# Causal scores of an attention and expert kernel: diagonal blocks split at 64 columns, nine masks per step, and the scatter of finished rows listed one tile later

## The chip, the cores and the metric

The kernel runs on one core of a Trainium2 chip. A core has five engines that run their own instruction streams and meet at semaphores: TensorE (PE in the rows, its weight loads PEld), VectorE (DVE), ScalarE (ACT), GpSimd (POOL) and SyncE (SP), which here issues plain DMAs. The metric is the device time of one execution in microseconds (us), before: 915.88, the median of three runs (915.38 to 918.72).

## The reference

The input x has shape 16 x 512 x 128. It is normalised over its last axis, and the result goes through an attention and through a mixture of experts; both are added to x.

```python
xn = _layernorm(x, axis=-1)
q, k, v = xn @ w_q, xn @ w_k, xn @ w_v           # 16 heads of 8, 4 key/value heads, then rms norm and rope on q, k
scores = einsum('bqhd,bkhd->bhqk', q, k) / sqrt(8)
scores = tanh(scores / 50.0) * 50.0
scores = where(causal, scores, -inf)             # a query sees keys up to its own position
y = einsum('bhqk,bkhd->bqhd', softmax(scores), v)
attn = y.reshape(B, S, 128) @ w_o
# experts: the 2 of 8 with the highest logit, each relu(xn @ W1 + b1) @ W2 + b2, weighted, + xn, layer norm
x = x + attn + ffn
```

## The kernel before

**Attention.** The 16 batches times 4 key/value heads make 64 steps. A step has 4 query heads (REP) and 4 blocks of 128 keys (T). Scores are computed transposed: keys lie on the 128 partitions, queries along the columns. Block i of the keys is needed only by queries from i*128 on, so its matmul has 512, 384, 256 or 128 columns; that is 1280 columns for a head and 5120 for a step. They are packed into five slots of 1024 columns (SLOT, SLOTS; the dictionary PLACE says where), each a pair of PSUM banks, `ps_score0` and `ps_score1` in turn. `scores` (L697) fills a slot on TensorE: the contraction is over 64 rows (q and k split into bf16 parts), so heads of even and odd number use the upper and the lower half of the array. `tanh` (L623) takes a whole slot from PSUM to `probs` in SBUF, and `exp` (L631) runs in place over slots 0 and 1 (unit 0) and then over slots 2 to 4 (unit 1). `mask` on GpSimd (L573) zeroes what lies below the diagonal in each 128 x 128 diagonal block, two instructions for unit 0 and three for unit 1 (MASKS is 5). `pv` (L712) multiplies by the values in fp32, with the 32 columns of `v_aug` of each head in its own quarter of the array; it waits for all masks of the step, and is in two halves (key block 0, then blocks 1 to 3). Around that run the parts for the next and the last batch: layer norm, transposes, q/k/v products, rms norm and rope, the split into bf16 parts, and the output projection.

**Experts.** Each token is sent to two experts. Its row is scattered into `rows_in` by an indirect DMA on GpSimd (L596, `scatter`), sorted by expert, in three parts of the batches (PARTS). The sorted rows are worked off in tiles of 128, one per "slot" of the order (a word that this code uses twice; below it is called a tile). For tile s, `slot(s)` loads rows and weights (SyncE), transposes the rows (L829), multiplies by W1 for tile s-2 (L847, relu at L657), and by W2 for tile s-4 (L835). VectorE adds bias and residue (L1171, L1175), and GpSimd sends the rows of tile s-4 to `rows_out` by an indirect DMA (L604). The buffers of loaded rows are a ring of X_RING = 9, those of results a ring of O_RING = 4; a load of rows (L450) waits for the store of the tile whose buffer it takes, and the load of W2 (L472) for the result of tile s-4.

**Order.** One list, ORDER, is made when the program is built (`make_order`). It is written by hand for each step (`attention_step`), with the tiles and the scatters spread over the steps by tables (SLOT_STEPS, SCATTER_STEPS). Every engine walks the same list and issues its share, so each engine works strictly in this order.

## Time and profile before

| | |
|---|---|
| median of three runs | 915.88 us |
| profiled execution | 912.72 us, of which the span (first to last instruction) 911.0 us |
| mean granted TensorE clock | 0.943 |
| TensorE busy | 754.6 us (83%), 7024 matmul records |
| ScalarE busy | 758.2 us (83%) |
| VectorE busy | 704.3 us (77%) |
| GpSimd busy | 474.6 us (52%) |

In a row, "L623" is line 623 of the kernel, `out<-in` the tiles written and read, and `xN` the number of instructions. An fp32 matmul leaves two records. The ends of matmuls in the profile are modelled, so the distance from the start of one group to the start of the next says more than its length. Idle time stands in front of the instruction that ended it, with the name of what it waited for. A share of busy time is a mean over the whole run; this program has stretches of very different kinds, so the rows below are mostly of single stretches.

### The profile page before, as it was taken

The page shows a single profiled execution, that of the slowest core. Times are in us where ns is not written, and L with a number is a line of the kernel's source. Part 1 is how long each engine was busy: PE and PEld are TensorE (multiplying, and loading weights), DVE is VectorE, ACT ScalarE, POOL GpSimd, SP SyncE. Part 2 cuts the span into 40 slices and gives each one's busy share as a digit, 9 for nine tenths or more (in the row PEclk, how much of TensorE's full clock was granted, in tenths as well). Part 3 has the DMA queues.
Part 4 walks back from the last instruction along what each step waited for, and adds up shares of the span by engine and source line. Part 5 has one row for each costly group of instructions (what it writes and reads, how often), then busy time and mean ns, then how long its engine had stood idle before and what let it go on. Part 6 is the DMA issues. An engine that isn't in the chain of part 4 may idle for free.

```text
span 911.0 us, 20706 instructions
## 1 busy us (share of the span) xinstructions
PE 754.6 (83%) x7024; PEld 525.9 (58%) x7024; DVE 704.3 (77%) x2067; ACT 758.2 (83%) x1068; POOL 474.6 (52%) x629
## 2 busy tenths in 40 slices
PE   2766489888798779998899898899999898995665
PEld 2623156656565557776677676667767576662322
DVE  7799868868467576687977889686667879969985
ACT  3397678678798769898899999999999899898692
POOL 1048833458888874343466767656444544434131
PEclk9998799899999989999999999999999999998776
DMA  5992143435555556655576757776667676762111
GB/s 161 355 303 79 36 125 93 127 107 163 157 157 157 147 153 186 180 148 160 169 200 204 218 174 216 196 197 202 184 189 227 185 202 183 221 187 77 36 48 57
DMA packets 110521, 149.51 MB, mean 164 GB/s; under 512 B 15745, under 2 KB 60929, under 8 KB 110417
## 3 DMA queue, kind: packets, MB, share of 16 engines
q1 hardware_dynamic: 101552, 129.95, 50.3%
q0 software_dynamic: 8864, 18.24, 5.6%
q8 instruction: 57, 0.93, 0.4%
q14 instruction: 48, 0.39, 0.1%
HBM read 115.68 MB, written 37.19 MB: 168 GB/s over the span
## 4 chain that ended last, share of the span: by engine, by line
PE 30%; DVE 23%; POOL 18%; ACT 17%; issue 7%; DMA 3%; SPq 1%; POOLq 0%; DVEq 0%
POOL rows_in L596 10%; ACT probs L623 7%; PE ps_y L712 7%; ACT probs L631 6%; PE ps_hid L847 5%; PE ps_misc L835 5%; POOL probs L573 5%; ACT hT L657 3%; PE ps_score L697 3%; POOL rows_out L604 3%; PE ps_misc L772 2%; PE ps_misc L720 2%; PE ps_misc L792 2%; PE ps_misc L829 1%; DVE xn_half L1218 1%
## 5 line engine op out<-in xcount | busy, mean ns | idle before, releaser
L623 ACT ACTIVATE probs<-ps_score 128x1024 f32<-128x1024 f32 x320 | 322.9, 1056 | 51.1 <-PE ps_score L697 50.9
L573 POOL TENSOR_SCALAR_AFFINE_SELECT probs<-probs 128x512 f32<-128x512 f32 (+1 forms) x320 | 182.7, 595 | 242.9 <-ACT probs L631 242.1
L631 ACT ACTIVATE probs<-probs 128x2048 f32<-128x2048 f32 (+1 forms) x128 | 302.7, 2365 | 2.0
L604 POOL DMA_INDIRECT rows_out<-o_row,xs x149 | 153.6, 1031 | 134.6 <-DVE o_row L1175 111.2
L657 ACT ACTIVATE hT<-ps_hid,w_t 128x128 f32<-128x128 f32 x596 | 173.3, 397 | 60.4 <-PE ps_hid L847 59.9
L712 PE MATMUL ps_y<-probs,v_aug 128*32 128x512 f32 (+3 forms) x2048 | 178.7, 470 | 25.7 <-POOL probs L573 25.4
L847 PE MATMUL ps_hid<-xsT,w_t 128*128 128x128 f32 x1192 | 163.9, 282 | 11.0 <-DMA w_t<-w_b 9.9
L835 PE MATMUL ps_misc<-w_t,hT 128*128 128x128 f32 x1192 | 163.9, 282 | 5.1 <-DVE o_row L1171 3.9
L835 PEld LDWEIGHTS ps_misc<-w_t,hT 128*128 128x128 f32 x1192 | 156.0, 203 | 6.5 <-DVE o_row L1171 4.4
L847 PEld LDWEIGHTS ps_hid<-xsT,w_t 128*128 128x128 f32 x1192 | 150.6, 198 | 12.6 <-DMA w_t<-w_b 10.7
L697 PE MATMUL ps_score<-qT,kT 64*128 64x512 bf16 (+3 forms) x1024 | 117.9, 314 | 41.0 <-ACT probs L623 37.5
L596 POOL DMA_INDIRECT rows_in<-xn_half,slot_i x128 | 132.3, 1033 | 32.2 <-issue 30.4
L712 PEld LDWEIGHTS ps_y<-probs,v_aug 128*32 128x32 f32 x2048 | 55.9, 114 | 90.8 <-issue 44.1
L697 PEld LDWEIGHTS ps_score<-qT,kT 64*128 64x128 bf16 x1024 | 35.1, 95 | 125.1 <-ACT probs L623 63.3
L1167 DVE COPY xsT<-ps_misc 128x128 f32<-128x128 f32 x149 | 42.6, 286 | 62.3 <-PE ps_misc L835 60.1
L1044 DVE COPY qT<-ps_misc 128x1024 bf16<-128x1024 bf16 x64 | 43.7, 686 | 32.1 <-PE ps_misc L772 31.9
L829 PE MATMUL ps_misc<-ident,xs 128*128 128x128 f32 x149 | 48.3, 324 | 10.8 <-DVE o_row L1171 6.5
L1175 DVE TENSOR_TENSOR o_row<-o_row,xs 128x128 f32<-128x128 f32 x149 | 51.4, 345 | 5.1
L772 PEld LDWEIGHTS ps_misc<-ident_b,q_rows 128*128 128x128 bf16 x512 | 33.7, 104 | 23.7 <-issue 14.2
L772 PE MATMUL ps_misc<-ident_b,q_rows 128*128 128x128 bf16 x512 | 42.2, 233 | 5.8 <-DVE qT L1044 4.0
L829 PEld LDWEIGHTS ps_misc<-ident,xs 128*128 128x128 f32 x149 | 21.0, 141 | 38.2 <-issue 23.0
L1171 DVE TENSOR_TENSOR o_row<-ps_misc,w_t 128x128 f32<-128x128 f32 x149 | 41.7, 280 | 0.0
(125 smaller groups left out, 838.5 us busy)
## 6 DMA issues: line engine op xcount, KB each, us to landing
w_t<-w_b SPq DMA_DIRECT2D x149, 320.0 KB
w_t<-w_b SPq DMA_DIRECT2D x149, 258.0 KB, 3.3
rows_in<-w_t SPq DMA_DIRECT2D x38, 258.0 KB, 4.8
xs<-rows_in SPq DMA_DIRECT2D x149, 64.5 KB, 2.9
space<-rows_out SPq DMA_DIRECT2D x16, 512.0 KB, 4.8
x_res<-in_x SPq DMA_DIRECT2D x16, 256.0 KB, 3.6
out<-xn_half SPq DMA_DIRECT2D x16, 256.0 KB, 2.4
rows_out<-o_row,xs POOLq DMA_INDIRECT x149
```

Of the source, the lines that this page charges most:

```text
L573: nc.gpsimd.affine_select(out=part, in_=part, compare_op=ALU.is_ge, fill=0.0, base=0, pattern=[[0, n] for n in part.shape[1:-1]] + [[1, P] ...
L596: pool.indirect_dma_start(rows_in[h], bass.IndirectOffsetOnAxis(ap=slot_i[:, j, t:t + 1], axis=0), xn_half[:, t % XT, :], None).then_inc(s ...
L604: pool.indirect_dma_start(rows_out[tile_part(m)], bass.IndirectOffsetOnAxis(ap=xs[m % X_RING][:, D:DW].bitcast(i32), axis=0), o_row[m % O_ ...
L623: nc.scalar.activation(probs[g % 2][:, k * SLOT:(k + 1) * SLOT], ps_score[(SLOTS * g + k) % 2][:, :], ACT.Tanh, scale=1.0 / (CAP * HD ** 0 ...
L631: nc.scalar.activation(v, v, ACT.Exp, scale=CAP).then_inc(exp_done, 1)
L657: last = nc.scalar.activation(hT[m % T_RING][:, c * P:(c + 1) * P], ps_hid[:, c * P:(c + 1) * P], ACT.Relu, bias=w1_t[m % W_RING][:, F + c ...
L697: last = nc.tensor.matmul(dst[:, at:at + cols], kT[par][rows, g % 2, i * P:(i + 1) * P], qT[par][rows, head // 2, i * P:SEQ], start=(at % ...
L712: last = nc.tensor.matmul(ps_y[32 * h:32 * h + 32, i * P:SEQ], v_aug[b % 2][:, i, g % 2, h % 2, :], probs[g % 2][:, at:at + SEQ - P * i], ...
L772: last = nc.tensor.transpose(bank[:, j * P:(j + 1) * P], q_rows[:, t, 2 * j:2 * j + 2, :, :].rearrange("p h r d -> p (h r d)"), ident_b[:, :])
L829: last = nc.tensor.transpose(bank[:, 0:P], xs[s % X_RING][:, 0:D], ident[:, :])
L835: last = nc.tensor.matmul(bank[:, P:2 * P], hT[m % T_RING][:, c * P:(c + 1) * P], w2_t[m % W_RING][:, c * P:(c + 1) * P], start=(c == 0 an ...
L847: last = nc.tensor.matmul(ps_hid[:, c * P:(c + 1) * P], w1_t[m % W_RING][:, c * P:(c + 1) * P], xsT[m % T_RING][:, :], start=(c == 0), sto ...
```

## The change

The part of each diagonal block that lies above the diagonal is not computed as widely as before. A key block of 128 rows is now cut at query column 64 of its diagonal block:

- a wide piece, all 128 keys and the queries from i*128 + 64 on: 448, 320, 192 or 64 columns (WIDE), 1024 for a head, so four slots for a step;
- a square piece, the first 64 keys and the first 64 queries of the block. The 16 squares of a step lie in half a slot: even heads on partitions 0 to 63, odd heads on partitions 64 to 127.

A step so has 4608 columns instead of 5120: four `tanh` of 1024 and one of 512 columns, an `exp` of 2048 and one of 2560. TensorE has 32 score matmuls and 32 value matmuls a step instead of 16 and 16. The square pieces of odd heads lie on partitions 64 to 127, so their values must lie there too: `v_low` is a copy of the first 64 partitions of `v_aug`, moved by one DMA a batch that SyncE issues after a wait for the values. The masks are eight `affine_select` of 2 x 64 columns and one product with a constant triangle (`causal`) over the 512 columns of the squares. Apart from that, the store of a tile's rows is listed one tile later (OUT_LAG = 1), the ring of loaded rows has 10 buffers, and LEAD stays 4.

On ScalarE, in the program's middle (steps of the second part of the tiles), a step stood so before; `hT` is the relu of the experts:

```order
L623 ACTIVATE probs<-ps_score 128x1024 [waits score_full]
L631 ACTIVATE probs<-probs 128x2048 [waits score_free]
L623 ACTIVATE probs<-ps_score 128x1024 [waits score_full]
L657 ACTIVATE hT<-ps_hid,w_t 128x128 [waits hid_full]
L657 ACTIVATE hT<-ps_hid,w_t 128x128 x3
L623 ACTIVATE probs<-ps_score 128x1024 [waits score_full]
L631 ACTIVATE probs<-probs 128x3072 [waits score_free]
```

and the same place now:

```order
L658 ACTIVATE probs<-ps_score 128x1024 [waits score_full]
L666 ACTIVATE probs<-probs 128x2048 [waits score_free]
L658 ACTIVATE probs<-ps_score 128x1024 [waits score_full]
L692 ACTIVATE hT<-ps_hid,w_t 128x128 [waits hid_full]
L692 ACTIVATE hT<-ps_hid,w_t 128x128 x3
L658 ACTIVATE probs<-ps_score 128x512 [waits score_full]
L666 ACTIVATE probs<-probs 128x2560 [waits score_free]
```

The order is the same; the fifth `tanh` and the second `exp` are shorter by 512 columns each.

On GpSimd, where the rows of the second part are scattered, a step before:

```order
L573 AFFINE_SELECT probs<-probs 128x4x128 [waits exp_done]
L573 AFFINE_SELECT probs<-probs 128x2x128
L573 AFFINE_SELECT probs<-probs 128x2x256
L596 DMA rows_in<-xn_half,slot_i 9216x129 x3
L604 DMA rows_out<-o_row,xs 8704x128 [waits o_ready] x2
L573 AFFINE_SELECT probs<-probs 128x2x128 [waits exp_done]
L573 AFFINE_SELECT probs<-probs 128x2x256
```

and now:

```order
L599 AFFINE_SELECT probs<-probs 128x2x64 [waits exp_done]
L599 AFFINE_SELECT probs<-probs 128x2x64 x3
L603 TENSOR_TENSOR probs<-probs,causal 128x512
L624 DMA rows_in<-xn_half,slot_i 9216x129 x3
L635 DMA rows_out<-o_row,xs 8704x128 [waits o_ready] x2
L599 AFFINE_SELECT probs<-probs 128x2x64 [waits exp_done]
L599 AFFINE_SELECT probs<-probs 128x2x64 x3
```

Three and two selects have become four selects with a product, and four selects; the stores keep their places, but each stores the tile before.

The value product on TensorE, second half of a step, between a score group and the transpose of a tile, before:

```order
L697 MATMUL ps_score<-qT,kT 128x384 x2
L712 MATMUL ps_y<-probs,v_aug 32x384 x4
L712 MATMUL ps_y<-probs,v_aug 32x256 x4
L712 MATMUL ps_y<-probs,v_aug 32x128 x4
L829 MATMUL ps_misc<-ident,xs 128x128 [waits xs_loaded7,misc_free1]
```

and now (of the sixteen square products the first two are shown; they go on in the same turn):

```order
L752 MATMUL ps_y<-probs,v_aug 32x320 x4
L752 MATMUL ps_y<-probs,v_aug 32x192 x4
L752 MATMUL ps_y<-probs,v_aug 32x64 x4
L759 MATMUL ps_y<-probs,v_aug 32x64
L759 MATMUL ps_y<-probs,v_low 32x64
```

The three wide blocks are 64 columns narrower, and square products on the two halves of the rows stand behind them.

The diff, cut to its core:

```diff
-MASKS = 5
+MASKS = 9
+OUT_LAG = 1
-X_RING, O_RING = 9, 4
-LEAD = X_RING // 2
+X_RING, O_RING = 10, 4
+LEAD = 4
...
+            if part[0] == "qk_rms" and part[2] == 0:
+                out.append(("v_low", part[1]))
...
+HALF = P // 2
+WIDE = [SEQ - P * i - HALF for i in range(T)]
+COLS = (SLOTS - 1) * SLOT + SLOT // 2
+def wide_slots():
     place = {}
+    for h in range(REP):
+        pair, a = h // 2, h % 2
+        for k, (first, second) in enumerate(((3, 0), (2, 1))):
+            at = (2 * pair + k) * SLOT + 512 * a
+            place[h, first] = at
+            place[h, second] = at + WIDE[first]
     return place
+def square_at(h, i):
+    return (SLOTS - 1) * SLOT + (h // 2) * T * HALF + i * HALF
...
+            def lower_values(b):
+                for half in range(2):
+                    sp.wait_ge(*freed(("qkv", b, half)))
+                if b >= 2:
+                    sp.wait_ge(pv_done, (b - 1) * KV)
+                sp.dma_start(v_low[b % 2][HALF:P, :, :, :, :].rearrange("p t u a d -> p (t u a d)"),
+                             v_aug[b % 2][0:HALF, :, :, :, :].rearrange("p t u a d -> p (t u a d)")).then_inc(v_low_in[b % 2], 16)
...
+                keep = dict(compare_op=ALU.is_ge, fill=0.0, channel_multiplier=-1)
+                for s in (0, 1) if unit == 0 else (2, 3):
+                    v = probs[g % 2][:, s * SLOT:(s + 1) * SLOT].rearrange("p (a c) -> p a c", a=2)
+                    for at in (0, WIDE[3 - s % 2]):
+                        part = v[:, :, at:at + HALF]
+                        nc.gpsimd.affine_select(out=part, in_=part, base=HALF, pattern=[[0, 2], [1, HALF]], **keep)\
+                            .then_inc(mask_done, 1)
+                if unit == 1:
+                    part = probs[g % 2][:, (SLOTS - 1) * SLOT:COLS].rearrange("p (x c) -> p x c", c=HALF)
+                    nc.gpsimd.tensor_mul(part, part, causal[:, :].unsqueeze(1).broadcast_to([P, 2 * T, HALF])).then_inc(mask_done, 1)
...
-                m = s - LAG
-                if m >= 0:
-                    pool.wait_ge(o_ready, m + 1)
+                if s >= LAG + OUT_LAG:
+                    out_rows(s - LAG - OUT_LAG)
...
+                cols = min(SLOT, COLS - k * SLOT)
...
+                        else:
+                            at = square_at(h, i) - k * SLOT
+                            last = nc.tensor.matmul(dst[HALF * a:HALF * a + HALF, at:at + HALF], keys[:, 0:HALF],
+                                                    queries[:, i * P:i * P + HALF], start=(at == 0), stop=True, skip_group_check=True)
...
+                for i in () if half == 0 else range(T):
+                    for h in range(REP):
+                        at, rows = square_at(h, i), slice(HALF * (h % 2), HALF * (h % 2) + HALF)
+                        values = (v_aug, v_low)[h % 2][b % 2]
+                        last = nc.tensor.matmul(ps_y[32 * h:32 * h + 32, i * P:i * P + HALF], values[rows, i, g % 2, h % 2, :],
+                                                probs[g % 2][rows, at:at + HALF], start=False, stop=(i == T - 1 and g % 2 == 1),
```

## Rows read from the trace of the kernel before

**Rows 1.** Stretches: length, busy us (instructions) of PE, PEld, DVE, ACT, POOL; clock, DMA.

```profile
64.00:119.00 55.00, 32.56 (x296) 16.07 (x292) 48.22 (x151) 39.97 (x31) 45.43 (x53) 0.81 0.24 82
196.00:332.00 136.00, 114.43 (x1041) 81.73 (x1035) 90.23 (x254) 112.70 (x165) 112.49 (x135) 0.94 0.54 154
345.00:800.00 455.00, 423.76 (x4145) 313.42 (x4144) 357.90 (x1032) 423.39 (x666) 240.04 (x312) 0.99 0.66 192
```

**Rows 2.** The chain of waits by line, shares: of 64 to 119, then of 196 to 332.

```profile
by line: POOL rows_in L596 51.8%; POOL probs L573 17.9%; issue 14.5%; PE ps_y L712 5.3%; DMA rows_in<-xn_half,slot_i 4.2%; PE ps_misc L736 3.0%; PE ps_misc L720 1.9%; PE ps_score L697 1.0%; POOL xn_half L591 0.5%
...
by line: POOL rows_in L596 40.9%; POOL probs L573 18.6%; POOL rows_out L604 17.2%; issue 16.0%; PE ps_y L712 2.1%; PE ps_misc L835 1.8%; PE ps_misc L772 1.4%; PE ps_hid L847 0.7%; POOL xn_half L591 0.4%; PE ps_misc L829 0.3%; PE ps_score L6
```

**Rows 3.** Single steps of the middle, same columns as rows 1.

```profile
454.30:466.60 12.30, 10.58 (x105) 7.26 (x104) 12.03 (x36) 12.27 (x20) 8.11 (x12) 1.00 0.73 212
466.60:478.90 12.30, 12.30 (x138) 9.38 (x137) 7.19 (x19) 12.27 (x21) 7.49 (x11) 1.00 0.70 198
...
491.10:506.90 15.80, 14.21 (x132) 10.93 (x132) 13.65 (x37) 13.51 (x25) 9.50 (x11) 1.00 0.82 245
```

**Rows 4.** Who waited for whom in 345 to 800: total us, times, longest.

```profile
PEld ps_score L697 <- ACT probs L623: 16.4, 19, 1.2
...
ACT hT L657 <- PE ps_hid L847: 24.7, 28, 3.3
```

**Rows 5.** Groups in 345 to 800: busy us, mean ns | idle before.

```profile
L631 ACT ACTIVATE probs<-probs 128x3072 f32<-128x3072 f32 x34 | 94.6, 2784 | 0.8
...
L604 POOL DMA_INDIRECT rows_out<-o_row,xs x106 | 108.4, 1023 | 96.4 <-DVE o_row L1175 81.8 <-issue 14.7
```

**Rows 6.** ScalarE's groups by shape, whole span.

```profile
L623 ACT ACTIVATE probs<-ps_score 128x1024 f32<-128x1024 f32 x320 | 322.9, 1056 | 51.1 <-PE ps_score L697 50.9
L631 ACT ACTIVATE probs<-probs 128x3072 f32<-128x3072 f32 x64 | 177.8, 2778 | 1.6
...
L631 ACT ACTIVATE probs<-probs 128x2048 f32<-128x2048 f32 x64 | 124.9, 1952 | 0.5
```

**Rows 7.** Pieces of the chain in 500 to 600: start us, us, what.

```profile
573.84 0.54 PE ps_score L697 x6
...
588.12 1.00 PE ps_y L712 x8
589.11 0.32 PE ps_score L697 x2
...
591.80 1.43 PE ps_y L712 x24
```

**Rows 8.** TensorE in order of time: start us, us; small matmuls of the experts' counts.

```profile
48.56 0.37 PE L801 MATMUL ps_misc<-ones_b,space 128*32 128x1 bf16 x8
...
177.25 0.56 PE L801 MATMUL ps_misc<-ones_b,space 128*64 128x1 bf16 x8 [0.79 <-DVE o_row L1171]
```

**Rows 9.** Their group by shape, whole span.

```profile
L801 PE MATMUL ps_misc<-ones_b,space 128*64 128x1 bf16 x8 | 0.6, 191 | 0.8 <-DVE o_row L1171 0.8
```

**Rows 10.** GpSimd in order of time: the masks of one step.

```profile
198.39 1.60 POOL L573 TENSOR_SCALAR_AFFINE_SELECT probs<-probs 128x512 f32<-128x512 f32 x3
...
206.25 1.01 POOL L573 TENSOR_SCALAR_AFFINE_SELECT probs<-probs 128x256 f32<-128x256 f32 x2
```

**Rows 11.** GpSimd's select by shape: at 128 columns, and at 512.

```profile
L573 POOL TENSOR_SCALAR_AFFINE_SELECT probs<-probs 128x512 f32<-128x512 f32 x192 | 132.8, 692 | 144.8 <-ACT probs L631 144.4
...
L544 POOL TENSOR_SCALAR_AFFINE_SELECT ident<-ident 128x128 f32<-128x128 f32 x1 | 0.3, 282 | 0.0
```

**Rows 12.** Pieces of the chain in 800 to 911.

```profile
878.87 2.75 ACT probs L623 x3
...
894.51 1.06 POOL probs L573 x2
...
895.61 4.10 PE ps_y L712 x32
```

**Rows 13.** Pieces of the chain in 536 to 552.

```profile
538.47 2.27 DMA rows_out<-o_row,xs
...
544.66 5.17 DMA w_t<-w_b
```

More of the change, by code:

```diff
@@ L165, in make_order @@
     return out
-ATTENTION = ("normalise_x", "scores", "y_transpose", "exp", "x_transpose", "pv", "qkv", "qk_rms", "y_tok", "split", "out_proj",
+ATTENTION = ("normalise_x", "scores", "v_low", "y_transpose", "exp", "x_transpose", "pv", "qkv", "qk_rms", "y_tok", "split", "out_proj",
              "k_transpose", "q_transpose")
@@ L173 @@
 USE = {part: n for n, part in enumerate(part for part in ORDER if part[0] in MISC)}
-def diag_slots():
+HALF = P // 2
+WIDE = [SEQ - P * i - HALF for i in range(T)]
+COLS = (SLOTS - 1) * SLOT + SLOT // 2
+def wide_slots():
     place = {}
-    for pair in range(2):
-        first, second = (0, 1) if pair == 0 else (3, 4)
-        for a in range(2):
-            h = 2 * pair + a
-            place[h, 0] = first * SLOT + 512 * a
-            place[h, 3] = second * SLOT + 512 * a
-            place[h, 1] = second * SLOT + 512 * a + 128
-            place[h, 2] = 2 * SLOT + 512 * a + 256 * pair
-    return place
-PLACE = diag_slots()
+    for h in range(REP):
[4 more added lines that the diff above has]
+            place[h, second] = at + WIDE[first]
+    return place
+def square_at(h, i):
+    return (SLOTS - 1) * SLOT + (h // 2) * T * HALF + i * HALF
+PLACE = wide_slots()
 def build_program(nc, x, w_q, w_k, w_v, w_o, b1t, w1t, w2t, wrt, br, b2, gamma, beta, rope, out):
@@ L253, in build_program @@
         v_aug = [sb(f"v_aug{i}", [P, T, 2, 2, 32]) for i in range(2)]
-        probs = [sb(f"probs{i}", [P, SLOTS * SLOT]) for i in range(2)]
+        v_low = [sb(f"v_low{i}", [P, T, 2, 2, 32]) for i in range(2)]
+        probs = [sb(f"probs{i}", [P, COLS]) for i in range(2)]
         y_raw = [sb(f"y_raw{i}", [P, SEQ]) for i in range(2)]
@@ L346, in build_program @@
         exp_done, mask_done = sem("exp_done"), sem("mask_done")
+        v_low_in = [sem(f"v_low_in{i}") for i in range(2)]
         pv_done, y_free = sem("pv_done"), sem("y_free")
@@ L515, in _ @@
                     tables()
+                elif part == "v_low":
+                    lower_values(a[0])
                 elif part == "picks":
@@ L613, in _ @@
                     slot(*a)
+                    if a[0] == NSLOT + LAG - 1:
+                        for m in range(NSLOT - OUT_LAG, NSLOT):
+                            out_rows(m)
         @block.scalar
@@ L679, in _ @@
         def _(pe):
[L680 removed]
+            pe.wait_ge(consts_made, 17)
             def scores(b, g, k):
@@ L689, in scores @@
                 dst = ps_score[n % 2]
-                for (h, i), at in sorted(PLACE.items(), key=lambda it: (it[1] % 512, it[1])):
-                    if at // SLOT != k:
-                        continue
-                    head = REP * g + h
-                    at -= k * SLOT
-                    cols = SEQ - P * i
-                    rows = slice(ROWS * (head % 2), ROWS * (head % 2) + ROWS)
-                    last = nc.tensor.matmul(dst[:, at:at + cols], kT[par][rows, g % 2, i * P:(i + 1) * P],
-                                            qT[par][rows, head // 2, i * P:SEQ], start=(at % 512 == 0), stop=True,
-                                            skip_group_check=True)
+                for i in ((3, 0), (2, 1), (3, 0), (2, 1), range(T))[k]:
+                    for h in ((0, 1), (0, 1), (2, 3), (2, 3), range(REP))[k]:
+                        head, a = REP * g + h, h % 2
+                        rows = slice(ROWS * a, ROWS * a + ROWS)
+                        keys, queries = kT[par][rows, g % 2, i * P:(i + 1) * P], qT[par][rows, head // 2, :]
+                        if k < SLOTS - 1:
+                            at = PLACE[h, i] - k * SLOT
+                            last = nc.tensor.matmul(dst[:, at:at + WIDE[i]], keys, queries[:, i * P + HALF:SEQ], start=(at % 512 == 0),
+                                                    stop=True, skip_group_check=True)
+                        else:
+                            at = square_at(h, i) - k * SLOT
+                            last = nc.tensor.matmul(dst[HALF * a:HALF * a + HALF, at:at + HALF], keys[:, 0:HALF],
+                                                    queries[:, i * P:i * P + HALF], start=(at == 0), stop=True, skip_group_check=True)
                 last.then_inc(score_full, 1)
@@ L708, in pv @@
                         pe.wait_ge(y_free, n // 2)
+                if half == 0 and g == 0:
+                    pe.wait_ge(v_low_in[b % 2], 16 * (b // 2 + 1))
                 for i in (0,) if half == 0 else range(1, T):
```

42 lines of the change are left out of this document (20 added, 22 removed).

## The prediction

> **What bounds the kernel now.** First the stretches [rows 1]. The shares of the whole span (TensorE and ScalarE 83% each) hide three kinds of time. From 345 to 800 us TensorE and ScalarE are both busy 423 of 455 us, at a granted clock of 0.99, VectorE 358 and GpSimd 240. From 196 to 332 and from 64 to 119 GpSimd is busy 83% and nobody else is over 88%. The chain of waits there is almost only GpSimd [rows 2]: its scatters, its stores, its masks and the gaps between its own DMA instructions ("issue") make 93% of 196 to 332 and 84% of 64 to 119. Any time added to a mask there is added to the end.
>
> Then single steps of the middle [rows 3]. One step of 12.3 us has ScalarE full and TensorE at 10.6; the next has both full; one of 15.8 has neither full, with VectorE at 13.7. So ScalarE sets some steps alone, and in others TensorE stands right behind it. Who waits for whom [rows 4] says the same: in 455 us TensorE's weight loads waited 16.4 us for a `tanh` to free its slot, and ScalarE 24.7 us for TensorE's expert products. A faster ScalarE can at most take away the first of these while TensorE's own work stays.
>
> **ScalarE.** Per step the fifth `tanh` and the second `exp` lose 512 columns each. The exp's slope is (2778 - 1952) / 1024 = 0.81 ns a column [rows 6], so 0.41 us each, 0.83 a step, 53 us over 64 steps. That is the whole possible gain; how much of it reaches the end is decided by the others.
>
> **TensorE.** Scores: the same 5120 columns pass, but 1024 of them as sixteen squares of 64. A slot now costs 0.54 - 0.32 = 0.22 us for its 512 columns on each half of the array, and the 0.10 left of 0.32 is for the change of how the array is divided [rows 7]. The four wide slots cost as before. The fifth holds eight squares for each half. Weights of 64 columns came every (0.56 - 0.19) / 7 = 0.053 us though only one column was streamed [rows 8, 9], so this sets the pace, not the 64 columns. Side by side the squares take 8 x 0.053 = 0.43 us instead of 0.22: +0.21. Bounds: 8 x 0.027, the pace of 32-column weights by the difference of the two rows, gives 0; one after another, 16 x 0.053 = 0.85, gives +0.63.
> Values: 1280 columns take 1.00 + 1.43 = 2.43 us [rows 7], 1.9 ns each with four heads side by side, and there are 1280 after it too. The division changes once more, from 128 x 32 to 64 x 32: +0.10. Ten passes of 64 columns stand where two of 128 did; at the same rate nothing, and if each takes as long as one of 128 (0.11 us), +0.55. I add 0.04, near the row. Sum per step: +0.35 (0.1 to 1.3).
>
> **GpSimd.** A step's masks take 1.60 and 1.01 us [rows 10]. One select of 128 columns is 282 ns [rows 11], of which some 0.04 overlaps with the next, so four are 1.0: unit 0 stays. Unit 1 is 1.0 and the product over 512 columns. The trace has no product of two tensors on GpSimd. Nearest is the select of 512, 0.6 to 0.7 us with one input; a second input at most doubles what an element costs in reads, 1.3, and I take 1.1, near that end. So 2.1 instead of 1.6: +0.5 (0 to +0.8).
> In the Trainium skill, "GPSIMD Engine Reference", section 3.1, a two-input operation takes about 2.6 cycles an element; an estimate from it is 512 x 2.6 / 1.2 GHz = 1.1 us. The sum would be the same by it, where by the rate of one input it would be 7 us lower.
>
> **Stores a tile later.** GpSimd stood 81.8 us in the middle before stores waiting for the row of the same tile [rows 5], with masks queued behind. After the change that row is a tile old and these waits mostly go. But TensorE rarely waited for a mask there, so this pays little by itself. It also frees SyncE: the load of rows behind a store, and the weights behind that load, start earlier. The chain went once that way, with 2.27 us of store and 5.17 us of weights [rows 13]. I count -2. The ring of ten is needed because the buffer is held a tile longer: the store that a load waits for is listed at the same place as before, so no load gets later.
> **Copy of values.** SyncE has one more DMA a batch and waits for VectorE's values first. Behind it in its queue are the loads of the next tile, listed some tiles before their use; VectorE took the values in the step before. I count 0; if this cover fails, the sixteen waits cost up to 1 us each. The added constants are made in the first microseconds, under the load of x: 0.
>
> **The sum.**
> - Middle, 34 steps (34 exps in rows 5): TensorE's work +0.35 x 34 = +12, its waits for `tanh` -16: -4.
> - GpSimd's stretches: masks are 18.6% of 136 = 25.3 us and 17.9% of 55 = 9.8 us of the chain [rows 2], at 2.6 a step 13.5 steps; x 0.5 = +7. The three steps before 64 us run on ScalarE, so the first scatter can start a little earlier: -2. Together +5.
> - End: from 861 to 894 the chain is ScalarE's [rows 12], four steps x 0.83 = -3.3; the last mask +0.5 and the last value product, at the lower clock, +0.4; step 58 -0.6: -3.
> - 119 to 196, where neither is full: -1. Stores: -2.
> Sum -5. The profiled execution was 912.7 us (span 911.0 and 1.7 around it), so 907.7; it lay 3.2 under the median of 915.9, and against that I say 911.
>
> **Rivals.**
> A, ScalarE was the true bound of the middle. For it: in rows 3 two of three steps have it full. Half of the 34 steps then give 0.83 each, -14 instead of -4, and if the squares cost TensorE only 0.1 its other waits shrink too, -5 more in all. 899 to 901; I take 899. Against it: in the step 466.6 to 478.9 TensorE had no idle time either.
> B, slower: the squares do not run side by side, or each small pass costs a fixed time. Place: the fifth slot and the end of the value product; price +1.0 a step instead of 0.35. From about +0.5 a step it decides, as the waits of 16 us are then used up. 34 x 1.0 - 16 = +18 in the middle, 22 above the forecast's -4, less 3 for steps where others bound: 930. For it: no row shows two halves of the rows writing the same bank. In the Trainium skill, "TensorEngine Tiling (Array Packing)", Restrictions and Gotchas, different row tiles cannot access the same PSUM bank at the same time; all squares of a slot lie in one bank. By that rule they would be taken in turn. Against it: the two halves write different partitions.
> C, slower: the product on GpSimd is dearer, near 2 us with its second read in the way of VectorE. +1.4 a step on 13.5 steps, +12 over the forecast: 923.
> D, that nothing changes in ScalarE's time can't be: the order of instructions shows the shorter shapes. What is left is that gains and losses just cancel.
>
> **Chances.** Forecast 0.44 (own range 904 to 918), A 0.22, B 0.20, C 0.10, cancelling 0.04. What a measurement of this kernel tells from no change is about 0.5%, 4.6 us, so 911.3 is the border. Of the forecast's 0.44 about 0.20 is faster, 0.23 the same, 0.01 slower. With A, faster is 0.42; with D, the same is 0.27; slower is 0.31. Range 897 to 932: it leaves out the far ends of A and B.
>
> **What would show it.** Right: ScalarE's busy time falls by 50 to 55 us and its waits for TensorE grow; the fifth score group takes 0.4 to 0.5 us, the squares of the value product 0.5 to 0.6 from start to start; the product on GpSimd is near 1.1 us; the stretch 64 to 119 gets longer by about 2 us and the one from 196 by about 5; GpSimd's waits for VectorE's rows fall from over 80 us in the middle to a few. Wrong: TensorE's waits in the middle shrink by more than 16 us (A), or the fifth score group is over 0.8 us (B).

## The result and the profile after

The changed kernel took 932.82 us (median of 3 runs, 930.72 to 935.99) against 915.88 before: the ratio is 1.0174, 95% interval 1.0128 to 1.0221. The forecast was 911 us, faster or the same, with a range to 932. It is slower, clear of its interval, though three runs leave open whether by more or less than 2%, and the forecast missed in sign.

The page of the changed kernel, busy time by engine (us, share of the span, instructions), the granted clock by slice, and the chain that ended last:

```profile
span 931.1 us, 27141 instructions
PE 773.2 (83%) x10095; PEld 580.2 (62%) x10096; DVE 712.7 (77%) x2067; ACT 709.4 (76%) x1068; POOL 526.9 (57%) x888
...
PEclk9977789989798998999999999999999899998896
...
PE 41%; DVE 31%; POOL 14%; issue 6%; ACT 5%; DMA 2%; SPq 0%; DVEq 0%; POOLq 0%
```

ScalarE's work fell as planned, from 758.2 to 709.4 us. The chain's share of ScalarE fell from 17% to 5%, but its place was taken by VectorE (23% to 31%) and TensorE (30% to 41%). The same three stretches as in [rows 1], and the same columns:

```profile
64.00:119.00 55.00, 30.24 (x412) 17.65 (x409) 46.13 (x147) 33.71 (x29) 44.66 (x65) 0.77 0.32 104
196.00:332.00 136.00, 111.50 (x1457) 83.75 (x1446) 84.67 (x226) 99.54 (x156) 112.12 (x165) 0.91 0.50 146
345.00:800.00 455.00, 420.01 (x5543) 330.09 (x5547) 352.06 (x989) 383.87 (x641) 266.99 (x437) 0.97 0.65 191
```

GpSimd is still busy 82% of the second stretch, and now 267 instead of 240 us in the third. Equal times no longer hold equal work, though, so the places of the steps say more. A step is told by the start of its first `tanh`:

| | before | after | longer by |
|---|---|---|---|
| start of step 3 | 67.8 | 65.2 | -2.6 |
| steps 3 to 22 (GpSimd's stretches, with 119 to 196) | 276.8 | 291.8 | +15.0 |
| steps 22 to 55 (the middle) | 441.9 | 452.2 | +10.3 |
| step 55 to the end of the span | 124.5 | 121.9 | -2.6 |

The four differences add to 20.1 us, the distance of the two profiled runs (932.82 and 912.72); the medians lie 16.9 apart. The start and the end went as forecast. The other two places were dearer: steps 3 to 22 by 9 us more than forecast (+6), the middle by 14 (it was to be 4 us shorter). The middle alone, steps 22 to 55, before and after, with the columns of [rows 1]:

```profile
344.63:786.46 441.83, 412.27 (x4020) 305.19 (x4019) 346.75 (x1000) 411.70 (x649) 234.41 (x304) 0.99 0.66 191
```

```profile
356.98:809.21 452.23, 423.86 (x5609) 333.65 (x5608) 354.53 (x999) 387.68 (x650) 264.13 (x439) 0.98 0.65 191
```

TensorE is busy 11.6 us longer, and its idle time only went from 29.6 to 28.4 us.

GpSimd's groups in 345 to 800 us (busy us, mean ns | idle before), against [rows 5, 11]:

```profile
L635 POOL DMA_INDIRECT rows_out<-o_row,xs x106 | 107.9, 1018 | 45.5 <-DVE o_row L1224 23.4 <-issue 22.0
L599 POOL TENSOR_SCALAR_AFFINE_SELECT probs<-probs 128x128 f32<-128x128 f32 x264 | 81.0, 340 | 131.5 <-ACT probs L666 131.3
L603 POOL TENSOR_TENSOR probs<-probs,causal 128x512 f32<-128x512 f32 x33 | 43.0, 1304 | 0.0
```

The store's waits for VectorE's rows fell from 81.8 to 23.4 us. The product is 1.30 us here, where the forecast took 1.1. One step's masks of the second unit in order of time (start us, us), against the 1.60 us of [rows 10]:

```profile
203.54 1.03 POOL L599 TENSOR_SCALAR_AFFINE_SELECT probs<-probs 128x128 f32<-128x128 f32 x4
204.55 1.26 POOL L603 TENSOR_TENSOR probs<-probs,causal 128x512 f32<-128x512 f32 x1
```

That is 2.29 us, +0.69 a step and not +0.5.

What the product does to its neighbour is seen on VectorE at the same microseconds as GpSimd's. First VectorE, then GpSimd, then TensorE, all in order of time:

```profile
588.73 0.29 DVE L1224 TENSOR_TENSOR o_row<-o_row,xs 128x128 f32<-128x128 f32 x1
588.94 3.03 DVE L1267 SCALAR_TENSOR_TENSOR xn_half<-xn_half,space,gb 128x128 f32<-128x128 f32 x4
592.07 1.15 DVE L1276 SCALAR_TENSOR_TENSOR xn_half<-xn_half,space,x_res 128x128 f32<-128x128 f32 x4
593.14 0.68 DVE L1087 COPY kT<-ps_misc 128x1024 bf16<-128x1024 bf16 x1
...
588.96 1.09 POOL L599 TENSOR_SCALAR_AFFINE_SELECT probs<-probs 128x128 f32<-128x128 f32 x4
590.03 1.26 POOL L603 TENSOR_TENSOR probs<-probs,causal 128x512 f32<-128x512 f32 x1
...
593.88 0.62 PE L819 MATMUL ps_misc<-ident_b,q_rows 128*128 128x128 bf16 x8 [2.27 <-DVE kT L1087]
594.43 0.61 PE L732 MATMUL ps_score<-qT,kT 64*128 64x64 bf16 x8
594.97 1.67 PE L752 MATMUL ps_y<-probs,v_aug 128*32 128x448 f32 x8
```

The same four VectorE instructions in the run without the product (e4, below):

```profile
545.22 1.13 DVE L1264 SCALAR_TENSOR_TENSOR xn_half<-xn_half,space,gb 128x128 f32<-128x128 f32 x4
```

Here they took 3.03 us, and GpSimd masked beside them for 2.33 of these (588.96 to 591.29). The copy of the keys (L1087) came late, and TensorE stood 2.27 us. Its granted clock was 1.00 until 595 us and then fell to the lower level (0.54 and 0.50 in the microseconds from 595 and 596), so the value passes took 1.67 us from start to start where they take 0.89 in this kernel at a clock of 1.00. A late copy so cost TensorE twice, once as idle time and once as slower work. This step took 16.5 us against 12.9 before.

To see whether that is one case or the rule, each VectorE instruction was compared with the tenth percentile of its own group (same line, operation and shape) as its undisturbed length, and the excess was summed by what lay beside it on GpSimd:

| kernel | beside | VectorE instructions | time side by side, us | excess, us |
|---|---|---|---|---|
| before | selects (512 and 256 columns) | 417 | 166.3 | 50.9 |
| after | selects (128 columns) | 397 | 139.0 | 12.7 |
| after | products (512 columns) | 112 | 69.7 | 46.8 |

Beside nothing on GpSimd the excess is 6.3 us in before and 4.9 after. These sums are estimates and move by some 3 us with the choice of the undisturbed length. So the narrow selects gave VectorE 38 us back, and the product took 47. That leaves VectorE's busy time near where it was (704.3 and 712.7), which hides both.

### The profile page after: what moved, and what is told of

Same layout as the page of the kernel before. It is cut to its first block, busy times and chain, and to the rows that moved or that the text cites. A ratio compares the mean times of both kernels' runs of the same rounds, so it can differ in the third digit from the quotient of the medians.

```text
span 931.1 us, 27141 instructions
## 1 busy us (share of the span) xinstructions
PE 773.2 (83%) x10095; PEld 580.2 (62%) x10096; DVE 712.7 (77%) x2067; ACT 709.4 (76%) x1068; POOL 526.9 (57%) x888
## 3 DMA queue, kind: packets, MB, share of 16 engines
q1 hardware_dynamic: 102832, 132.05, 48.8%
## 4 chain that ended last, share of the span: by engine, by line
PE 41%; DVE 31%; POOL 14%; issue 6%; ACT 5%; DMA 2%; SPq 0%; DVEq 0%; POOLq 0%
PE ps_y L752 8%; PE ps_misc L882 8%; PE ps_hid L894 7%; POOL rows_in L624 7%; PE ps_misc L819 3%; PE ps_score L732 3%; POOL probs L599 3%; PE ps_misc L767 2%; ACT probs L658 2%; POOL rows_out L635 2%; PE ps_y L759 2%; PE ps_misc L876 2%; POOL probs L603 2%; ACT probs L666 2%; DVE xn_half L1240 2%
## 5 line engine op out<-in xcount | busy, mean ns | idle before, releaser
L658 ACT ACTIVATE probs<-ps_score 128x1024 f32<-128x1024 f32 (+1 forms) x320 | 294.3, 963 | 72.7 <-PE ps_score L732 48.6
L599 POOL TENSOR_SCALAR_AFFINE_SELECT probs<-probs 128x128 f32<-128x128 f32 x512 | 155.9, 339 | 278.5 <-ACT probs L666 278.0
L666 ACT ACTIVATE probs<-probs 128x2048 f32<-128x2048 f32 (+1 forms) x128 | 274.7, 2146 | 2.0
L635 POOL DMA_INDIRECT rows_out<-o_row,xs x149 | 151.6, 1017 | 66.8 <-DVE o_row L1224 35.1
L752 PE MATMUL ps_y<-probs,v_aug 128*32 128x448 f32 (+3 forms) x2048 | 154.5, 425 | 37.3 <-POOL probs L603 37.1
L894 PEld LDWEIGHTS ps_hid<-xsT,w_t 128*128 128x128 f32 x1192 | 151.1, 199 | 10.4 <-DMA w_t<-w_b 8.6
L732 PE MATMUL ps_score<-qT,kT 64*128 64x64 bf16 (+3 forms) x1024 | 91.0, 281 | 17.0 <-ACT probs L658 14.3
L603 POOL TENSOR_TENSOR probs<-probs,causal 128x512 f32<-128x512 f32 x64 | 82.6, 1291 | 0.0
L732 PEld LDWEIGHTS ps_score<-qT,kT 64*128 64x128 bf16 x1024 | 30.7, 95 | 61.5 <-ACT probs L658 24.3
L1224 DVE TENSOR_TENSOR o_row<-o_row,xs 128x128 f32<-128x128 f32 x149 | 53.7, 361 | 5.2
L736 PEld LDWEIGHTS ps_score<-qT,kT 64*64 64x64 bf16 x1024 | 22.1, 113 | 40.9 <-ACT probs L658 22.9
```

The costliest lines, as they stand in the source:

```text
L599: nc.gpsimd.affine_select(out=part, in_=part, base=HALF, pattern=[[0, 2], [1, HALF]], **keep)\
L603: nc.gpsimd.tensor_mul(part, part, causal[:, :].unsqueeze(1).broadcast_to([P, 2 * T, HALF])).then_inc(mask_done, 1)
L635: pool.indirect_dma_start(rows_out[tile_part(m)], bass.IndirectOffsetOnAxis(ap=xs[m % X_RING][:, D:DW].bitcast(i32), axis=0), o_row[m % O_ ...
L658: nc.scalar.activation(probs[g % 2][:, k * SLOT:k * SLOT + cols], ps_score[(SLOTS * n + k) % 2][:, 0:cols], ACT.Tanh, scale=1.0 / (CAP * H ...
L666: nc.scalar.activation(v, v, ACT.Exp, scale=CAP).then_inc(exp_done, 1)
L732: last = nc.tensor.matmul(dst[:, at:at + WIDE[i]], keys, queries[:, i * P + HALF:SEQ], start=(at % 512 == 0), stop=True, skip_group_check= ...
```

## The experiments

All ratios are to the kernel before, with their 95% intervals. The middle of one profiled run moves by several us from run to run (by 8.0 us between two kernels of equal median below), so single stretches are read for their order of size, and verdicts rest on the medians.

### Is it the stores a tile later?

The changed kernel without the lag (`OUT_LAG = 0`, ring of nine):

> The changed kernel with the stores listed at their old place and the ring of rows at 9, so the split and the nine masks alone. Theory G (GpSimd: its dearer masks lengthen the stretches that it sets and slow VectorE in the middle) and theory T (TensorE: more changes of the array's division in a middle that it bounds): the time stays where it is, 929 to 936. Theory L (the later stores are the harm): back to about 918, as the 17 us would be theirs.

935.18 us, ratio 1.0200 (1.0158 to 1.0242). The other way round, the kernel before with the stores a tile later and the ring of ten:

> The kernel before with the stores one tile later and a ring of 10 rows, nothing else. G and T: 912 to 918, at best 3 us faster, since its waits on GpSimd rarely held anyone. L: 925 or more.

914.62 us, ratio 0.9959 (0.9935 to 0.9984). Both say the same: the lag helps by a few us, or at least does no harm.

### What is a shorter ScalarE worth?

```diff
-                nc.scalar.activation(probs[g % 2][:, k * SLOT:(k + 1) * SLOT], ps_score[(SLOTS * g + k) % 2][:, :],
+                cols = SLOT if k < SLOTS - 1 else SLOT // 2
+                nc.scalar.activation(probs[g % 2][:, k * SLOT:k * SLOT + cols], ps_score[(SLOTS * g + k) % 2][:, 0:cols],
```

In the kernel before; the `exp` is cut likewise, and the part of the probabilities that is left out stays zero.

> The kernel before, but the fifth tanh takes 512 columns instead of 1024 and the second exp 2560 instead of 3072; the rest of that slot is left at zero, so that part of the attention is left out. TensorE, GpSimd and VectorE have the same work as before. It is the gain from ScalarE alone. By the prediction's own terms (16 us of waits in the middle, 3 at the end, 2 at the start, 1 between) 894 to 900. If ScalarE's gain is lost anyway, because TensorE and VectorE close the gap: 908 or more. If ScalarE was the true bound of the middle: 885 or less.

908.3 us, ratio 0.9887 (0.9841 to 0.9933). Of 49 us of ScalarE's time some 10 reached the end, and in the profiled run none of it in the middle: steps 22 to 55 took 441.6 us against 441.9. Who waited for whom there (us, times, longest), against [rows 4]:

```profile
POOL rows_out L606 <- DVE o_row L1178: 106.6, 60, 5.9
...
ACT hT L660 <- PE ps_hid L850: 45.7, 49, 3.4
```

ScalarE's waits for TensorE went from 24.7 to 45.7 us: it became faster and then stood. The median lies at the edge of the range in which the gain is lost (908 or more), far from 885 or less: rival A (ScalarE the true bound) falls.

### What does the product cost?

The changed kernel with the product taken out, the squares left unmasked, and nothing else changed:

```diff
-                if unit == 1:
-                    part = probs[g % 2][:, (SLOTS - 1) * SLOT:COLS].rearrange("p (x c) -> p x c", c=HALF)
-                    nc.gpsimd.tensor_mul(part, part, causal[:, :].unsqueeze(1).broadcast_to([P, 2 * T, HALF])).then_inc(mask_done, 1)
```

> The changed kernel without the product over the 512 columns of squares on GpSimd, so those squares are not masked. The product takes 1.26 us in the trace. Both theories: 13.5 steps in the stretches that GpSimd sets, x 1.26 = 17 us less, 916. T: no more than that, 914 to 919. G: the middle gets its share too, as VectorE is no longer slowed and TensorE waits less for it: 905 to 910.

887.75 us, ratio 0.9670 (0.9621 to 0.9720), lower than either theory allowed. The page:

```profile
PE 757.9 (86%) x10096; PEld 571.9 (65%) x10096; DVE 664.3 (75%) x2067; ACT 708.9 (80%) x1068; POOL 442.8 (50%) x824
```

One product of 1.3 us a step is worth 45 us, 0.7 us a step. VectorE, which lost no instruction, is busy 48 us less (712.7 to 664.3), the 46.8 of the table above. Everything else in the change together, with the squares unmasked, makes the kernel 3.3% faster than before. Its middle, steps 22 to 55:

```profile
334.79:770.64 435.85, 417.81 (x5611) 329.31 (x5608) 332.27 (x1000) 387.26 (x648) 217.73 (x406) 0.99 0.69 198
```

Of the 16.4 us by which the changed kernel's middle is longer, 10.4 are idle time of TensorE (28.4 against 18.0) and 6.0 are TensorE busy longer with the same instructions (423.9 against 417.8), at a mean granted clock of 0.98 against 0.99.

The kernel before, with one product a step on a spare tile and nothing split:

> The kernel before with nothing changed but one product of 128x512 f32 on GpSimd a step, of a spare tile with a constant, at the end of the masks of the second unit (PV waits for it too). V and G both price it as in the changed kernel, where taking it away brought 45 us: 945 to 970 us, with VectorE busy about 750 us. Theory S (the product hurts only because of the split: the masks are late there and the ScalarE work is shorter): 918 to 930 us.

965.07 us, ratio 1.0551 (1.046 to 1.0642): +49 us, and VectorE's busy time is 750.3. The product costs about the same without the split, so its price does not come from the split's own timing (theory S falls).

```profile
L580 POOL TENSOR_TENSOR spare<-spare,ident 128x512 f32<-128x512 f32 x64 | 84.7, 1323 | 0.0
```

### GpSimd's time, or VectorE's?

The product has two prices: 1.26 us of GpSimd, and what VectorE loses. In the next kernel a memset takes the product's place (squares unmasked), which takes nearly as long (1.16 us against 1.29) but reads nothing:

```diff
-                    part = probs[g % 2][:, (SLOTS - 1) * SLOT:COLS].rearrange("p (x c) -> p x c", c=HALF)
-                    nc.gpsimd.tensor_mul(part, part, causal[:, :].unsqueeze(1).broadcast_to([P, 2 * T, HALF])).then_inc(mask_done, 1)
+                    nc.gpsimd.memset(spare[:, :], 0.0).then_inc(mask_done, 1)
```

> The product over the squares is replaced by a memset of 1250 columns on GpSimd at the same place: GpSimd is as long at work (the memset of 512 columns took 0.52 us in the trace of before, the product 1.26 us) but reads nothing, and the squares stay unmasked. Theory V (the product does its harm by holding VectorE off: 112 VectorE instructions that lay beside a product were 46.8 us over their usual length in the changed kernel): 888 to 905 us, near the kernel without the product (887.8), VectorE busy about 665 us. Theory G (the harm is GpSimd's own 1.26 us a step ahead of PV and of the rows): 920 to 935 us, near the changed kernel. Between the two, 905 to 920, both have a share.

917.27 us, ratio 1.0010 (0.9978 to 1.0042), in the range where both theories have a share: 30 of the 45 us are back. But the memset was not free for VectorE either. Its group, and three VectorE groups, first with the memset, then with the product, then with neither (one fence for each kernel):

```profile
L603 POOL MEMSET spare<- 128x1250 f32 x64 | 74.0, 1156 | 0.0
...
L1224 DVE TENSOR_TENSOR o_row<-o_row,xs 128x128 f32<-128x128 f32 x149 | 45.6, 306 | 5.2
L992 DVE TENSOR_SCALAR xn<-x_res,mv,rstd 128x128 f32<-128x128 f32 x64 | 22.7, 514 | 0.4 <-DVE qT L1093 0.4
L1267 DVE SCALAR_TENSOR_TENSOR xn_half<-xn_half,space,gb 128x128 f32<-128x128 f32 x64 | 18.6, 351 | 0.2 <-DVE qT L1093 0.2
```

```profile
L1224 DVE TENSOR_TENSOR o_row<-o_row,xs 128x128 f32<-128x128 f32 x149 | 53.7, 361 | 5.2
...
L1267 DVE SCALAR_TENSOR_TENSOR xn_half<-xn_half,space,gb 128x128 f32<-128x128 f32 x64 | 26.7, 477 | 0.2 <-DVE qT L1093 0.2
L992 DVE TENSOR_SCALAR xn<-x_res,mv,rstd 128x128 f32<-128x128 f32 x64 | 25.3, 464 | 0.4 <-DVE qT L1093 0.4
```

```profile
L1221 DVE TENSOR_TENSOR o_row<-o_row,xs 128x128 f32<-128x128 f32 x149 | 45.6, 306 | 5.1
...
L1264 DVE SCALAR_TENSOR_TENSOR xn_half<-xn_half,space,gb 128x128 f32<-128x128 f32 x64 | 18.3, 346 | 0.2 <-DVE qT L1090 0.2
L989 DVE TENSOR_SCALAR xn<-x_res,mv,rstd 128x128 f32<-128x128 f32 x64 | 17.9, 347 | 0.4 <-DVE qT L1090 0.2 <-issue 0.2
```

The two forms with two inputs (L1224, L1267) are slowed by the product (361 and 477 ns against 306 and 346) and not at all by the memset (306 and 351). The form with one f32 input (L992) is slowed by both. The Trainium skill ("SBUF — State Buffer", section Who interferes with whom) says that "a DVE instruction with two SBUF inputs contends with a GpSimd instruction that reads SBUF, not with one that only writes it", that `tensor_scalar` can enter a mode which contends with GpSimd, and that the second to issue blocks until the first is done. By that rule the three groups come out as here, and the trace agrees on the size too: 16 scalar_tensor_tensor instructions that lay beside a product for 16.8 us were 16.4 us too long.

Now the other half, VectorE's time without GpSimd's: the product is made by VectorE, just ahead of the second half of PV, which alone waits for it.

```diff
+            def squares(b, g):
+                dve.wait_ge(exp_done, (b * 4 + g) * 2 + 2)
+                part = probs[g % 2][:, (SLOTS - 1) * SLOT:COLS].rearrange("p (x c) -> p x c", c=HALF)
+                V.tensor_tensor(part, part, causal[:, :].unsqueeze(1).broadcast_to([P, 2 * T, HALF]), ALU.mult).then_inc(square_done, 1)
```

> The product is made by VectorE instead of GpSimd, just ahead of the second half of PV, which alone waits for it; the output stays whole. VectorE then has some 0.7 us a step of its own (128x512 f32 products of VectorE took 0.68 to 0.71 us), about what it lost to GpSimd's product (46.8 us over 64 steps = 0.73), and GpSimd is free of 1.26 us a step. Theory V, if VectorE's time alone counts: 915 to 932 us, VectorE busy about 708 us. Theory G, if GpSimd's time counts: 888 to 905 us. Under V with a product that fills VectorE's idle time instead of holding up an instruction in the chain: 895 to 915.

911.39 us, ratio 0.9957 (0.9929 to 0.9984): 21 us under the changed kernel, 24 over the one without a product. That is in the third range, of a product that fills VectorE's idle time (895 to 915), and near its upper end.

```profile
L1282 DVE TENSOR_TENSOR probs<-probs,causal 128x512 f32<-128x512 f32 x64 | 45.1, 705 | 0.0
```

VectorE is busy 705.7 us, only 7 under the changed kernel, so most of the 21 us is put down to GpSimd's freed time; that is argued, not shown by itself. Some 9 of the 24 us lie in the opening: step 3 starts at 74.7 us instead of 66.0 without a product, and in the first 76 us TensorE waited 7.6 us, in two waits, for VectorE's product.

Two selects instead of the product, on the same 512 columns, the lower 64 partitions a second time:

> The product over the squares is replaced by two selects on GpSimd over the same 512 columns (all 128 partitions, then the lower 64); the output stays whole. Selects of 512 columns took 0.63 us each in before, so GpSimd has 1.26 us a step as with the product, with one input read instead of two. If the second input is what makes the product costly to VectorE (46.8 us lost beside 69.7 us of product, against 51 us lost beside 166 us of selects in before), about 25 us of VectorE's time comes back: 917 to 926 us. If only GpSimd's time counts: 928 to 938 us, as the changed kernel.

924.17 us, ratio 1.0081 (1.0055 to 1.0107). That is in the range expected if the second input is what makes the product costly to VectorE (917 to 926). With 1.40 us a step GpSimd is at work longer than with the product (0.69 and 0.71 us each), and yet the kernel is 9 us faster than the changed one; VectorE is busy 695.8 instead of 712.7. So VectorE's 17 us were worth at least about 9 of the end.

By stretches, from one profiled run each (us); the last row is a kernel shown further down, the one with the product on VectorE and six selects a step instead of eight:

| kernel | mask of the squares, a step | steps 3 to 22 | steps 22 to 55 | VectorE busy |
|---|---|---|---|---|
| no product | none | 268.8 | 435.8 | 664.3 |
| memset | GpSimd 1.16 | 286.3 | 446.1 | 680.2 |
| two selects | GpSimd 1.40 | 291.4 | 444.9 | 695.8 |
| after | GpSimd 1.29 | 291.8 | 452.2 | 712.7 |
| product on VectorE | VectorE 0.70 | 272.4 | 448.8 | 705.7 |
| the same, six selects | VectorE 0.72 | 265.9 | 440.8 | 706.6 |

From step 3 to 22 GpSimd's time decides nearly alone: 0.92 us a step come from a memset of 1.16, 1.19 from two selects of 1.40, 1.21 from the product of 1.29, and 0.19 from the product on VectorE. This is 23 of the product's 45 us; 16 lie in the middle and 7 behind it. One path there is plain to see: TensorE waited 12.6 + 18.7 us for the product ahead of its value passes in the stretches from 64 to 119 and 196 to 332, where before it waited 9.9 + 11.2 us for the selects. In the middle it waited only 0.5 us for the product.

In the middle the kernel without a mask of the squares is the shortest of these and the changed kernel the longest (+0.50 us a step; without the lag its middle is 451.9, so this value recurs), and the memset (+0.31) and the two selects (+0.28) lie between. The two kernels with the product on VectorE have the same median (911.39 and 911.61) but middles of 448.8 and 440.8: the profiled run of the first was the slowest of its ten, 920.7 us, that of the second the fastest, 907.2 us. TensorE had the same passes in both, busy 421.6 us at a granted clock of 0.98 and 414.9 at 1.00, which is 6.7 of the 8.0 us. So how GpSimd's and VectorE's time share the middle's 16 us is not settled by these runs.

### Can the mask be put where it costs less?

TensorE can add a constant to the scores ahead of `tanh`: the identity times a tile of 0 and -30000. `tanh` then gives -1 and the exponential exp(-50), which is nothing beside the others. For the squares:

```diff
+                if k == SLOTS - 1:
+                    last = nc.tensor.matmul(dst[:, 0:2 * T * HALF], ident_b[:, :], causal[:, :], start=False, stop=True, skip_group_check=True)
```

> The squares are masked by TensorE: one matmul of 512 columns a step, identity by a constant of 0 and -30000, added to their scores in PSUM, so that tanh gives -1 and the exponential exp(-50); no product anywhere. GpSimd and VectorE are as in the kernel without the product (887.8 us, 0.967 of before), TensorE has 0.22 us a step more (512 columns at 2.4 GHz), 14 us in all. Theory: the product's place was the harm and TensorE takes the mask nearly free: 888 to 902 us, ratio 0.968 to 0.983, VectorE busy 665. Rival: TensorE is the bound now, and each added pass costs fully and more (clock, ScalarE later): 902 to 912 us.

892.96 us, ratio 0.9739 (0.9707 to 0.9771). The added pass in order of time, with the squares ahead of it and the next work behind:

```profile
504.30 0.44 PE L734 MATMUL ps_score<-qT,kT 64*64 64x64 bf16 x16
504.67 0.39 PE L737 MATMUL ps_score<-causal,ident_b 128*128 128x512 bf16 x1
504.89 1.05 PE L783 MATMUL ps_misc<-w_out,yT 128*128 128x128 f32 x8
```

It takes 504.89 - 504.67 = 0.22 us of the queue, and the whole is 5 us over the kernel without any mask of the squares, where 64 x 0.22 = 14 us are added. TensorE is busy 13.4 us more (771.3 against 757.9) and idle 8.4 us less (119.6 against 128.0): most of the added work went into its idle time.

Joining the two pairs of neighbouring selects, six instead of eight a step, was tried with the product on VectorE and with the squares on TensorE:

> As the kernel with the product on VectorE, and the two pairs of selects that lie side by side (rows 3 and 0 of the slot, 128 columns in one piece) become one select each of 256 columns: six selects a step instead of eight. A select of 256 columns took 0.41 us (median) against 2 x 0.29, so GpSimd is 0.17 us a select, 0.34 us a step, 22 us in all shorter. Theory G: 5 to 10 us under the kernel with the product on VectorE. Theory V: the wider select may hold VectorE off more, so 0 to 5 us over it, or within 2 us.

> As the kernel with the squares masked by TensorE, and the two pairs of neighbouring selects joined, six selects a step instead of eight. With the product on VectorE this join made no difference (911.6 against 911.4). GpSimd 10 us shorter in all. If GpSimd's time counts at the rate by which the product's went (about 20 us for 81 us): 2 to 4 us under the kernel with the squares masked by TensorE; if not, within 2 us of it.

911.61 us, ratio 0.9942 (0.9910 to 0.9975), so no difference beside 0.9957; and 888.91 us, ratio 0.9699 (0.9664 to 0.9733), beside 0.9739. The second is 4 us better, within reach of the intervals; it stays open whether it is more than nothing.

All masks on TensorE: eight more passes of 128 columns a step for the diagonal pieces, and GpSimd makes none; PV waits for ScalarE alone.

```diff
+                for a in (0, 1) if k < SLOTS - 1 else ():
+                    step = WIDE[(3, 2)[k % 2]] // HALF
+                    part = dst[:, 512 * a:512 * a + 256].rearrange("p (i c) -> p i c", c=HALF)[:, 0:step + 1:step, :]
+                    last = nc.tensor.matmul(part, ident_b[:, :], upper[:, :].rearrange("p (i c) -> p i c", c=HALF), start=False, stop=True, skip_group_check=True)
...
-                    pe.wait_ge(mask_done, n * MASKS + MASKS)
+                    pe.wait_ge(exp_done, 2 * n + 2)
```

> All masks are made by TensorE: beside the 512 columns for the squares, eight matmuls of 128 columns a step for the diagonal pieces; GpSimd makes none (it loses 156 us of selects, and PV waits for ScalarE's exponentials alone). TensorE has 8 x 0.07 + 0.22 = 0.8 us a step more, 50 us in all, against 21 us of PE waiting for the last mask and 2 us of GpSimd a step in the stretches where GpSimd's rows end last. If TensorE is the bound: 915 to 935 us. If GpSimd and the wait for masks are still worth more than TensorE's passes: 880 to 895 us.

875.45 us, ratio 0.9545 (0.9516 to 0.9573): 4.5% faster than before and 57 us faster than the changed kernel, with the whole output. This is below both ranges that were expected (915 to 935 and 880 to 895). The page, with the chain by line:

```profile
PE 795.8 (91%) x10672; PEld 589.8 (67%) x10672; DVE 654.6 (75%) x2067; ACT 713.1 (81%) x1068; POOL 288.0 (33%) x314
...
PE ps_hid L890 13%; PE ps_misc L878 12%; PE ps_y L748 11%; PE ps_score L722 6%; PE ps_score L731 4%; PE ps_y L755 3%; PE ps_misc L763 3%; ACT probs L648 3%; PE ps_misc L815 3%; ACT probs L656 2%; PE ps_misc L795 2%; PE ps_misc L872 2%; PE p
```

and two of the three stretches:

```profile
196.00:332.00 136.00, 133.16 (x1836) 100.16 (x1828) 93.40 (x285) 122.77 (x195) 91.16 (x93) 1.00 0.71 196
345.00:800.00 455.00, 447.88 (x5954) 345.27 (x5950) 336.44 (x1047) 397.48 (x661) 139.06 (x139) 1.00 0.66 192
```

GpSimd and its lines have left the chain's head, and TensorE is busy 133 of 136 and 448 of 455 us at a granted clock of 1.00, where the changed kernel had 111.5 and 420 at 0.91 and 0.97. Steps 3 to 22 take 250.6 us instead of 291.8. TensorE is the bound now, and its added passes show in the middle: 446.4 us against 436.9 with the squares alone.

## Why the prediction was wrong, point by point

**ScalarE's time: nearly right.** 50 to 55 us were forecast off its busy time, 48.8 came, and its waits for TensorE's expert products grew (24.7 to 55.0 us in the middle of the changed kernel). That most of it would not reach the end was right too.

**TensorE's cost: too high, harmless.** The fifth score slot takes 0.37 us from start to start (504.67 - 504.30 in the fence above), not 0.43; the squares of the value product add 0.15 us a step, to 2.58. Together +0.2 us a step, not +0.35; without the product TensorE's busy time in the middle grew by 5.5 us, 0.17 a step. Rival B falls: sixteen squares of both halves of the rows write one bank in 0.37 us, 0.023 each, where one after another they would take 0.44 at the rate of [rows 7] (512 columns in 0.22 us). "TensorEngine Tiling (Array Packing)" in the Trainium skill, by which they would be taken in turn, is not borne out by this row: taken in turn, each pass would also have to take less than half of the 0.053 us that [rows 8] show.

**The GpSimd term: mis-sized twice.** The product takes 1.26 us in its stretches where 1.1 was taken, so a step has +0.69 and not +0.5. And it was charged to 13.5 steps, since 119 to 196 was held to be bound by others; it got 3 us longer instead of 1 shorter. Nineteen steps of 0.69 are 13 us, and 15.0 came; the forecast had +6 for the same steps.

**"Middle: -4": the step that failed.** It summed TensorE's new work (+12) against its old waits (-16), and put the product at nothing there, because GpSimd was busy only 240 of 455 us. Without the product the sum comes out near the forecast: TensorE's work +5.5, its idle time -11.6, together -6.0. But even there its waits for `tanh` fell only from 16.4 to 12.5 us, so most of the gain came another way; VectorE was busy 14.5 us less in the middle (332.3 against 346.8), and by which path that helped is not shown. With the product the work grew by 11.6 and the idle time shrank by only 1.2, so +10.3 (the waits for `tanh` were 9.8 us). That the +11.6 is so near the forecast's +12 is luck: half of it is the same work at a lower granted clock. But the product is not only GpSimd's time. It holds VectorE off, whose queue feeds TensorE with keys, queries and rows: 46.8 us of VectorE's time over the run, and the product cost the middle 16.4 us. The forecast named this only in rival C ("its second read in the way of VectorE"), at a chance of 0.10, and priced it as a longer product on GpSimd in 13.5 steps. C named the right instruction and the right neighbour, but neither the price nor the place: the product was 1.29 us and not near 2, it was VectorE that grew, and the middle, which C left out, held 16 of the 45 us. C's 923 us is below the 932.82 measured. (A's own terms, -10 and another -5 against 911, add to 896 and not 899.) The trace of before already had the sign: VectorE's instructions beside the wide selects were 50.9 us too long, and the prediction did not ask what stood beside them.

**Stores a tile later: right in sign.** -2 forecast, -4 measured (-1.5 to -6). The waits in the middle fell to 23.4 us, more than "a few".

**Copy of values: right.** No engine waited for `v_low` in the trace.

**Start and end: near, but by one run each.** Step 3 starts 2.6 us earlier (forecast 2), the end is 2.6 us shorter (forecast 3). In the changed kernel without the lag the start is 1.1 us earlier and the end 1.0 us longer, and without the product the end is 9.2 us shorter, so part of the agreement is luck: the product's cost there was in no term but the last mask's.

## What to carry to other kernels

- Before an elementwise product is put on GpSimd, count VectorE's instructions that read SBUF beside it: its price is what GpSimd takes on the chain and what VectorE loses. Here each product of 1.3 us cost VectorE 0.7 us and the end 0.7 us.
- Time that TensorE stands can come back a second time, as a lower granted clock: of the product's 16.4 us in the middle 6.0 were the same TensorE work, done slower. Compare TensorE's busy time at equal work, and not only its idle time.
- An engine that is busy half of a stretch does not hide an operation that blocks a fuller neighbour; to see it, compare the mean length of the neighbour's groups with and without something beside them.
- A causal mask ahead of a capped `tanh` can be a TensorE pass of a constant into the same PSUM; here that was worth 57 us against eight selects and a product on GpSimd.

## What the hardware showed that was not expected

- A GpSimd product of 128x512 f32 with two inputs takes 1.25 us at least and is hardly disturbed (mean 1.29), while VectorE's instructions beside it are held off for 67% of the time side by side. Beside a memset it is 35% (23.3 of 67.2 us), beside selects of 512 and 256 columns 31%, beside selects of 128 columns 9%.
- With the narrow selects it is rather GpSimd that is held up: in the changed kernel the 68 with nothing beside them on VectorE took 290 ns in the mean, the other 444 took 346, and the 155 of these that lay mostly beside VectorE's TENSOR_TENSOR 401.
- A select of 512 columns takes about as long on 64 partitions as on 128 (0.71 and 0.69 us).
- A pass of 512 bf16 columns that adds to a full bank of scores is 0.22 us, and sixteen 64x64 squares on both diagonal quarters of the array 0.37 us.
